# Moving the splits of the second norm, the second norm's centre, and dropping three folded rounds in a one-core audio tower

### What is the reference?

```python
# x: (64, 64, 375); padded to T = 376, windows of 8 -> 47 tokens per batch
h = tok(x)                              # softmax-weighted sum over each window of 8
h = h + attn(layernorm(h))              # 8 heads, d = 64, no causal mask, ctx from x itself
h = h + ffn(layernorm(h))               # gelu, 8 experts, argmax gate

# tok
scores = einsum('bwkf,of->bwko', xp, w) + b
pooled = sum(xp * softmax(scores, axis=2), axis=2)
# attn
q, k = x @ Q, x @ K
attn = softmax(q k^T / sqrt(d)); out = (attn @ x) @ VO
# ffn
H = gelu(xf @ W1 + b1); probs = softmax(H @ Wg + bg); e = argmax(probs)
out = probs[e] * (H @ Wd[e] + bd[e])
```

### What does the change do?

Five edits. Rounds 9, 10 and 11 are no longer folded. GpSimd splits the tokens of norm 4 in loop step 8 in place of 11, and those of norm 5 in step 12 in place of 13. In steps 12 and 14 it splits the squares of norms 4 and 5 ahead of that step's `normalise` in place of behind it. TensorE does the centring of norm 1 and one filler matmul ahead of `flip_x(3)` and `make_g(3)` in place of behind them. ScalarE's `evac_g(3)` goes behind the norm's squares, `exp(1)` and the inverse root, and VectorE's `row_sum(1)` and `row_sum(2)` go one place forward, the latter ahead of `window_sum(9)`.

```diff
--- before.py
+++ after.py
@@ -46,7 +46,7 @@
     EARLY = 8
     NWB = 3
 
-    FOLDED = (6, 7, 8, 9, 10, 11)
+    FOLDED = (6, 7, 8)
 
     GROUPS = [(0, 2), (8, 6)]
 
@@ -226,11 +226,11 @@
             return pair, g, i // 4, i % 4
 
 
-        PRODUCTS = {1: [9, 10], 2: [11], 3: [12], 4: [13], 5: [14], 6: [15]}
+        PRODUCTS = {n - 8: [n] for n in range(9, NROUND)}
 
         SUMS_AHEAD = {8: [15]}
         SUMS = {4: [11], 5: [12], 6: [13], 7: [14]}
-        SPLIT_AT = {11: 4, 13: 5}
+        SPLIT_AT = {8: 4, 12: 5}
         MEAN_AT = {9: 3, 12: 4, 14: 5}
         VAR_AT = {9: 3, 12: 4, 14: 5}
 
@@ -414,18 +414,16 @@
             product(8)
             fold(8)
             for i in range(LAST + 1):
+                if i in MEAN_AT and i > 10:
+                    split_squares(MEAN_AT[i])
                 if live(i - 1):
                     normalise(i - 1)
                 for n in PRODUCTS.get(i, []):
                     product(n)
-                    if n in FOLDED:
-                        fold(n)
                 if i == WEIGHTS_AT:
                     fine_weights()
                 if i in SPLIT_AT:
                     split_tokens(SPLIT_AT[i])
-                if i in MEAN_AT and i > 10:
-                    split_squares(MEAN_AT[i])
 
             def fine_hidden(t):
                 pool.wait_ge(s_hc, t + 1)
@@ -559,10 +557,10 @@
             evac_g(1)
             exp(0)
             evac_g(2)
+            spread(1)
+            exp(1)
+            inverse_root(1)
             evac_g(3)
-            spread(1)
-            inverse_root(1)
-            exp(1)
             evac_t(0)
             swapped(1)
             exp(2)
@@ -769,12 +767,12 @@
             max_sub(1)
             row_sum(0)
             window_sum(8)
+            row_sum(1)
             scale(1)
             max_sub(2)
-            row_sum(1)
             max_sub(3)
+            row_sum(2)
             window_sum(9)
-            row_sum(2)
             window_sum(10)
             for i in range(4, NSTEP + 1):
                 if i in MEAN_AT:
@@ -1063,10 +1061,10 @@
             scores(1)
             flip_x(2)
             make_g(2)
+            centre(1)
+            idle_work(1, 4)
             flip_x(3)
             make_g(3)
-            centre(1)
-            idle_work(1, 4)
             variance(1)
             scores(2)
             idle_work(2, 4)
```

### What does the profiler show before the change?

How to read it: one execution, slowest core, us unless ns; L and a number is a source line. 1 busy time by engine, 2 the same in 40 slices (tenths; PEclk the granted TensorE clock), 3 DMA queues, 4 the chain that set the end, 5 groups by cost and what they waited for, 6 DMA issues and landing times.

```text
span 177.7 us, 4774 instructions
## 1 busy us (share of the span) xinstructions
PE 158.3 (89%) x1912; PEld 109.8 (62%) x1912; DVE 125.7 (71%) x240; ACT 100.8 (57%) x179; POOL 85.6 (48%) x90
## 2 busy tenths in 40 slices
PE   7596997949999999999969899998999999999970
PEld 4261242524678678777858677766768677767750
DVE  2426836794888889997647768638767977977893
ACT  2003214664777888797868797685482792771200
POOL 6400904788999955334944653642190450421400
PEclk9999999999999999999999999999999999999997
DMA  0999990093223200000000000000000100100101
GB/s 15 305 350 378 379 186 0 12 240 111 89 90 95 84 4 4 0 4 4 0 4 4 0 2 4 6 4 0 0 19 6 22 12 9 22 16 12 24 16 27
DMA packets 14543, 11.36 MB, mean 64 GB/s; under 512 B 8217, under 2 KB 14521, under 8 KB 14521
## 3 DMA queue, kind: packets, MB, share of 16 engines
q1 hardware_dynamic: 12723, 10.67, 20.2%
q10 hardware_dynamic: 1797, 0.39, 1.1%
HBM read 10.23 MB, written 0.82 MB: 62 GB/s over the span
## 4 chain that ended last, share of the span: by engine, by line
PE 65%; DVE 12%; issue 6%; POOL 6%; ACT 5%; DMA 4%; SPq 1%; POOLq 0%; DVEq 0%; ACTq 0%
PE bank L1115 16%; PE bank L980 5%; PE bank L953 5%; PE bank L992 5%; PE bank L1003 5%; PE bank L966 4%; DMA x_sb<-in_x_dram 4%; PE bank L1017 3%; POOL Ex L375 3%; PE bank L877 3%; PE bank L890 3%; PE bank L885 2%; DVE ysel L843 2%; ACT GXall L496 2%; DVE x_sb L840 2%
## 5 line engine op out<-in xcount | busy, mean ns | idle before, releaser
L375 POOL TENSOR_TENSOR Ex<-Ex,rrec 128x752 f32<-128x752 f32 x16 | 23.2, 1449 | 25.7 <-DVE rrec L738 25.7
L436 POOL TENSOR_TENSOR h_fine<-x_sb,h_coarse 128x752 fp32r<-128x752 f32 x8 | 14.4, 1806 | 28.4 <-DVE gates_sq L832 20.8
L840 DVE TENSOR_TENSOR x_sb<-bank,gates_sq 128x512 f32<-128x512 f32 x24 | 16.5, 687 | 8.4 <-PE bank L1115 8.3
L1115 PE MATMUL bank<-wd_coarse,h_coarse 128*128 128x512 f32 x48 | 20.6, 429 | 0.0
L496 ACT COPY GXall<-bank 128x504 f32<-128x504 f32 x32 | 17.1, 589 | 4.8 <-PE bank L953 4.8
L736 DVE TENSOR_REDUCE rsum<-Ex 128x16 f32<-128x752 f32 x16 | 14.9, 933 | 6.9 <-ACT Ex L501 6.8
L1115 PE MATMUL bank<-wd_coarse,h_fine 128*128 128x512 f32 x48 | 18.9, 394 | 0.0
L1115 PE MATMUL bank<-wd_fine,h_coarse 128*128 128x512 f32 x48 | 18.9, 394 | 0.0
L843 DVE TENSOR_REDUCE ysel<-x_sb 128x64 f32<-128x512 f32 x24 | 16.5, 686 | 0.8
L726 DVE TENSOR_REDUCE rmax<-bank 128x16 f32<-128x752 f32 x16 | 14.7, 922 | 2.1 <-PE bank L966 2.1
L980 PE MATMUL bank<-ident,Ex 111*128 111x111 f32 x128 | 15.5, 264 | 0.5 <-DVE C L700 0.3
(11 more groups left out here) (122 smaller groups left out, 305.4 us busy)
## 6 DMA issues: line engine op xcount, KB each, us to landing
x_sb<-in_x_dram SPq DMA_DIRECT2D x8, 750.0 KB, 11.8
wb<-wrows SPq DMA_DIRECT2D x16, 188.0 KB, 3.5
out_dram<-osb SPq DMA_DIRECT2D x23, 23.5 KB
wd_sb<-in_L_ffn_Wd_dram SPq DMA_DIRECT2D x2, 256.0 KB
k_sb<-in_L_attn_K_dram ACTq DMA_DIRECT2D x2, 64.0 KB, 4.9
VOg<-in_L_attn_VO_dram ACTq DMA_DIRECT2D x4, 32.0 KB, 6.7
w_sb<-in_L_ffn_W_dram SPq DMA_DIRECT2D x2, 64.0 KB
out_dram<-osb SPq DMA_DIRECT2D x7, 3.2 KB
```

The lines of the kernel that those rows point to most:

```text
L375: pool.tensor_tensor(v, v, rrec[k % 2][:, :].unsqueeze(2).to_broadcast([P, 16, NW]), ALU.mult).then_inc(s_pn, 1)
L840: link(dve, nc.vector.tensor_tensor(z[:, j % 2, :, :], psY[j].rearrange("p (c e) -> p c e", e=E), gate[:, 2 * j + b2, :].unsqueeze(1).to_b ...
L1115: last = mm(psY[j], h[t % 2][:, c, t0:t0 + P], w[:, c, :], start=(c == 0 and i == 0), stop=(c == HCH - 1 and i == 2))
```

### How fast was the old version?

| | |
|---|---|
| median of 3 runs | 180.24 us (179.75 to 184.07) |
| the profiled execution | 179.55 us, span 177.7 us |
| granted TensorE clock | 0.995 of full speed |
| TensorE matmul busy | 158.3 us (89%) |
| VectorE busy | 125.7 us (71%) |
| ScalarE busy | 100.8 us (57%) |
| GpSimd busy | 85.6 us (48%) |
| chain that ended last | PE 65%, DVE 12%, issue 6%, POOL 6%, ACT 5% |

### What was expected?

TensorE was taken to bound the attention loop between 45 and 107 us. From 180.24 us, 2.8 us for the four late waits (net) and 1.1 us for the early part came off: 176.3 us, range 175.0 to 178.2.

### Faster or slower?

Change in run time: -3.1%.

The changed kernel took 174.84 us (median of 4 runs, 174.51 to 175.18) against 179.77 us for the kernel before (median of 3 runs, 179.75 to 180.24): ratio 0.9686, 95% interval 0.9625 to 0.9748; the two medians by themselves give 0.973. That is 4.9 us less, where 3.9 us was forecast, and it lies just under the forecast range of 175.0 to 178.2 us.

A forecast was written before the change was run, and what follows sets the result against it.

The forecast's parts named there:

- The four waits are worth 3.0 us: Centring and variance matmuls of norms 4 and 5 wait on GpSimd's splits; all four waits go, 3.0 us in all.
- Perhaps 0.2 us comes back where ScalarE becomes tighter: In the steps with norms 4 and 5, ScalarE's added norm work returns perhaps 0.2 us, leaving 2.8 us.
- The early part gives 1.1 us, the length of TensorE's gap: Centre and filler run in TensorE's 1.15 us gap ahead of the fourth step's flips; what follows comes about 1.1 us sooner.
- Dropping the folds counts zero: Unfolded rounds cost VectorE about 0.4 us each, three times, and give GpSimd 1 us each; counted as zero.
- Evicting the fourth step's block later is hidden: The later eviction costs nothing, as the fourth step's scores wait for the third step's subtraction anyway; no size given.
- Norm 4's split fits in step 8: Norm 4's tokens are whole after step 7; a coarse and a fine pass fit GpSimd's 3.28 us idle in step 8.
- The normalisation pushed back by the squares is read two steps on: With squares split ahead of it on GpSimd, that step's normalisation comes under 1 us later but is read two steps on.
- The way it would have ended slower: Window sums and GpSimd's wait for squares, steps 4 to 14, outweigh the four waits: about 181.5 us; over 2% slower 0.02.

### Why the direction was right and the size too small

The changed kernel took 174.84 us against 179.77, ratio 0.9686 (0.9625 to 0.9748). The forecast was 176.3 us with a range of 175.0 to 178.2: faster, as measured, but a gain of 3.9 us in place of 4.9, so the time fell below the range. The step that failed is the price of the waits: idle times as the rows list them were added up, and the same waits measured from start to start are 0.9 us more in the late part and 0.35 us more in the early part.

**Main cause of the gain: shown.** TensorE bounds the attention loop, and four of its matmuls stood waiting for operands that GpSimd split too late in its list. With the splits of norms 4 and 5 moved and nothing else changed, the kernel took 176.33 us against 179.55, ratio 0.9804 (0.9783 to 0.9825), and TensorE's transposes of the step behind the last wait began at 105.18 us in place of 108.53: 3.35 us of the 4.8 us by which the whole change has TensorE ahead there. The rest is the early part, 1.45 us: norm 1's centring and the filler matmul fill a gap of TensorE, and the norm and all behind it come sooner. The moves of the tokens and of the squares were not run apart from each other.

**"The four waits are worth 3.0 us": the mechanism was right, the size was not.** I added the idle times that the rows of the four waiting matmuls list (1.56, 0.31, 0.81, 0.32 us). From the start of the transposes in front to the start of the waiting matmul it was 2.54, 1.29, 1.79 and 1.30 us before the change, and it is 0.75 us in all four places once nothing is waited for: 3.92 us. A TensorE group without a wait starts before the drawn end of the group ahead (0.75 us into transposes drawn 0.98 us long), so idle time counted from that end leaves out 0.23 us per wait, 0.9 us in four.

**"Perhaps 0.2 us comes back where ScalarE becomes tighter": right in kind, too small.** I expected ScalarE, which has the norm's work as well in these steps, to become the tighter engine. TensorE now waits 0.26 us for a copy of probabilities and 0.19 us for a copy of the context, and its lead falls from 5.35 to 4.78 us: 0.57 us. Net of that the late part gave 3.35 us where I had 2.8.

**"The early part gives 1.1 us, the length of TensorE's gap": 1.45 us.** The same error, and one more. The gap of 1.15 us listed ahead of the fourth step's flips was 1.21 us from start to start (2.01 us from the start of `make_g` to that of the flips before; 0.80 us from `make_g` to what follows it after, with no wait). And the variance matmul of norm 1 began 0.87 us behind the filler matmul before, where what follows the filler without a wait starts 0.63 us behind it: 0.24 us of waiting for squares, which ended at 42.93 us and were read from 42.99, and no row lists it as idle time.

**"Dropping the folds counts zero": true of the folds alone, not of GpSimd's list.** I asked only what the longer window sums cost VectorE, and passed over the diff's other edit of GpSimd's list, which multiplies one round per step in place of two in step 1. In the kernel before, the normalisation of step 1 stood behind two products and two folds and ended at 50.2 us, just as the transposes that read it began at 50.25: a second limit right behind the first, invisible as a wait. With folds and products both as before in the otherwise changed kernel, TensorE waited 1.47 us for that normalisation, the transposes stayed at 50.25 us and the kernel took 176.05 us against 179.55, ratio 0.9798. With the folds back alone it took 174.74 us (ratio 0.9681), with the two products back alone 174.41 us (0.9674): either edit is enough, and with neither the early gain shrinks from 1.45 us to 0.26. The zero for the folds came out by luck: it held because the diff had another edit of the same list, which my account left out. VectorE's longer window sums cost nothing that was measured: with the folds back (174.74 us) and without (174.84 us) the times differ by 0.1 us.

**"Evicting the fourth step's block later is hidden": right, and with VectorE's new order it was needed.** In the changed kernel that eviction ends at 44.54 us and the subtraction that the same scores wait for at 45.99; the scores start at 46.14. With ScalarE's old order (eviction, squares, inverse root, exponential) under the otherwise changed kernel it took 177.88 us, ratio 0.9929 (0.9893 to 0.9965). TensorE then waits 1.54 us for the squares, and 0.57 and 1.01 us for VectorE behind them.

**"Norm 4's split fits in step 8": right.** In the changed kernel its two passes (0.50 and 1.00 us) start at 72.96 us, right behind that step's normalisation, and of the 3.28 us that GpSimd had idle there, ahead of the next normalisation, 1.77 us are left.

**"The normalisation pushed back by the squares is read two steps on": right.** In the changed kernel the first one pushed back ends at 92.05 us, and the transposes that read it start at 95.26 with no wait; none behind them waits for a normalisation either. The way it would have ended slower, longer window sums and GpSimd's waits bringing VectorE and GpSimd onto the path in steps 4 to 14, did not come up: GpSimd has no share of the chain after (6% before), and from 50.0 to 94.6 us the chain is TensorE alone. VectorE has 15% of it (12% before), but no window sum of these steps is on it: from 94.6 to 98.4 us, in steps 13 and 14, the chain goes over VectorE's maximum, residual and norm, and from 98.7 to 103.7 us over ScalarE, which is where the 0.57 us went back.

The forecast started from 180.24 us, where the kernel before measures 179.77: 0.47 us of the 1.46 us between forecast and measured time. The rest is gain. In the profiled executions (179.55 and 174.51 us) it is 1.45 us early, 3.35 us late, and about 0.2 us in the feed-forward part: TensorE is 4.8 us ahead at its first expert matmul (115.35 against 120.14 us), and the last VectorE instruction starts 5.0 us sooner. No run shows what gave that 0.2 us.

### What carries over to other kernels?

Price a wait of TensorE by the distance from start to start, against the same pair of instructions where nothing is waited for, and not by the idle time its row lists; here the one gives 3.92 us and the other 3.0. Before counting an engine's gap as gain, look for what else has to be ready by the new, earlier time: a producer that ends just as its reader starts shows no wait, and takes the whole gain. When a list on an in-order engine is rearranged, ask of each item who waits for it, since an item moved earlier also stands in front of its neighbours: with the squares left behind the normalisation, the tokens moved forward made TensorE wait 2.28 us and the ratio was 0.9969.

### What had not been expected of the hardware

The granted clock of TensorE fell behind one wait. With the squares of norms 4 and 5 split behind the normalisation again in the otherwise changed kernel, a matmul waited 2.28 us by its row, after a stretch from 50 to 88 us in which TensorE worked without a gap at a granted clock of 1.00; the granted clock was 0.83 from 92 to 96 us and 0.74 from 96 to 100 us, 16 matmuls took 1.53 us in place of 0.87 at the lower of the two levels (1.2 GHz) for part of them, and about 1.6 us went in addition to the wait. The wait of 1.56 us in the kernel before left the clock at 1.00 (88 to 94 us). So a distance that grew by 2.5 us cost 4.1 us in this execution. The seven executions of this kernel took 178.31 to 183.90 us, at mean granted clocks between 0.988 and 0.954; only this one has a trace, so how much of that spread lies behind the wait is not shown. The Trainium skill, TensorE: Matmul & The Clock Gate, "What's actually happening", names the same two levels and says that the engine's own activity sets them; the trace agrees, with the clock at 1.00 up to 92 us, the fall behind the 2.28 us wait, and 1.00 again from 100 us on.
